# Cross-attention row sums by one VectorE instruction, five of eight scaled blocks on VectorE, and a longer run of waits ahead of ScalarE's loop

## The chip, the cores and the metric

The kernel runs on one core of one Trainium2 chip. The metric is device time in microseconds (us) of that core; less is better. Engines are called as in the profile: PE (TensorE matmul; its weight loads are PEld), DVE (VectorE), ACT (ScalarE), POOL (GpSimd) and SP (SyncE, here the issuer of most DMAs).

## What is computed

One block of a gated cross-attention transformer: 8 sequences of 256 tokens of width 256, a context of 64 tokens for each, 8 key/value groups with two query heads each of width 128, then a mixture of 8 experts (2 taken for each token) with a shared expert. Cut to what matters:

```python
def _gqa(q, k, v):
    scores = einsum('bsghd,btgd->bghst', q, k) / sqrt(128)
    p = softmax(scores, axis=-1)
    return einsum('bghst,btgd->bsghd', p, v)

ln_out = _ln(layernorm(x), ln_w, ln_b)                       # 8 x 256 x 256
q  = _ln(fp8_linear(ln_out, wq,  q_in_scale))                # 16 heads
k  = _ln(fp8_linear(ln_out, wk,  k_in_scale))                # 8 groups
v  =     fp8_linear(ln_out, wv,  v_in_scale)
qx = _ln(fp8_linear(ln_out, wqx, qx_in_scale))               # queries for the context
kx, vx = split(ctx @ w_kv_x.T); kx = _ln(kx)
cat = concat(_gqa(q, k, v), _gqa(qx, kx, vx))                # self and cross attention
x = x + tanh(g_xattn) * (fp8_round(cat / proj_smooth) @ wproj.T) * scales
z = layernorm(x)
x = x + tanh(g_ffn) * (top-2 experts of z, weighted, + shared expert of z)
```

`fp8_linear` divides its input by a vector (one for each of q, qx, k, v), rounds it to fp8 and multiplies.

## The kernel before

The work is cut into 64 steps: step n = 8 b + g is sequence b, group g. Each engine's program is written by hand as a list of `tick(b, g)`, and the engines meet only at semaphores (`done(engine, semaphore, step)` waits). A tick holds pieces of several steps, since a step's work is spread over six ticks: in tick n the engines project step n (`project_q`, `project_x`, `project_kv` on PE into the PSUM banks A0, A1 and T0), take the scores of step n-1 against its own sequence (`scores_self`, banks S1 and S0) and of step n-2 against the context (`scores_cross`, bank S0), and finish steps n-3 to n-5 (probabilities to fp16, transposed by DMA, times v, projected out into bank JB by `project_out`, line 549, the last PE work of a tick). Batch 0 (ticks 0 to 7) is written out, since the weights are prepared in it; batches 1 to 7 are one loop of eight ticks that runs seven times; behind it come five ticks that drain the steps, and then the experts. "Tick g" below is the tick with that g in a batch.

What the change touches:

- `exp_cross` (ACT, line 919): four exponentials of 128 rows x 64 columns for step n-2, each with `accum_out`, which gives the row's sum in `lsum`. The sums end in `sums` (DVE, line 1242), one reciprocal of all eight sums of a step, which POOL waits for in `normalise_px` and `normalise_p` (lines 1710 and 1717). The exponentials of the self scores (`exp_self`, line 908) have `accum_out` too.
- `front_scale`, on ACT (line 795) and on DVE (line 1108): once in a batch, in tick 2, the normalised rows of the next sequence, which PE has turned into bank A1 (`transpose_tokens`, line 432), are scaled to the four inputs of the projections, eight blocks of 128x256 (m = 0 to 7). ACT does four; DVE waits until ACT is done (`fr_ya`) and does the other four. PE may not write A1 again before both are done: in tick 3 `project_q` for the second half of the rows waits for `fr_ya` and `fr_yd` (line 456).
- The order of DVE's tick (lines 1303 to 1340): query read-outs (`read_q`, line 1220), sums of squares, variances, maxima, low parts, `maxima` of the two self scores, `sums`, and at the end what a batch has once: statistics of rows (ticks 0, 1 and 5), `front_scale` (tick 2), the clip (tick 3), the rounding (tick 7).
- `PLACE` (lines 42 and 1027): ACT executes that many equal waits, all long satisfied, ahead of tick 0, which only move the following instructions on in its program.

Of the kernel before, what the change touches and what calls it, by code (L numbers as in the profile page):

```python
# [11 lines left out]
ALU = mybir.AluOpType  # L12
ACT = mybir.ActivationFunctionType
AX = mybir.AxisListType

P = 128
B, S, SC, H = 8, 256, 64, 256
G, HPG, D = 8, 2, 128
NH = G * HPG
HC = H // P  # L20
# [18 lines left out]
PHASES = ((0, NE, 0, NT0), (NE, NT, NT0, NT1))  # L39
WORDS = ((0, -(-NT0 // 8)), (-(-NT0 // 8), -(-NT1 // 8)))  # L40
DL = 3
PLACE = 40
LATE = 6
FIN0 = 2 * (M0 // FS) - 1
EPS = 1e-5
# [29 lines left out]
def build(nc, x, wallT, wpT, w13T, w2e, s1T, s3T, s2, gateT, ctxT, vecs, scal, ident, rconst, rtri, out):  # L75
    ctx = ExitStack()
    with ctx:
        def sb(name, shape, dt):
            return ctx.enter_context(nc.sbuf_tensor(name, shape, dt))

        def sem(name):
            return ctx.enter_context(nc.semaphore(name))


        A0, A1, T0, T1, S0, S1, VB, JB = (ctx.enter_context(nc.psum_tensor(n, [P, 512], F32))
                                          for n in ("A0", "A1", "T0", "T1", "S0", "S1", "VB", "JB"))
# [11 lines left out]
        ysc = sb("ysc", [P, 8], F32)  # L98
        ybi = sb("ybi", [P, 8], F32)
# [31 lines left out]
        yq = zq[:, :, :, :].bitcast(BF16)  # L131
# [3 lines left out]
        ss = sb("ss", [P, 2, NU], F32)  # L135
        var = sb("var", [P, 2, NU], F32)
        rstd = sb("rstd", [P, 2, NU], F32)
        qT = sb("qT", [P, 2, 2, HPG, S], F32)
        kT = sb("kT", [P, 2, KT], F32)
        prob = sb("prob", [P, 2, ST, PJ, P], F32)  # L140
        probx = sb("probx", [P, 2, PJ, SC], F32)
        nmx = sb("nmx", [P, 2, 8], F32)
        lsum = sb("lsum", [P, 2, 8], F32)
        rl = sb("rl", [P, 2, 8], F32)
# [7 lines left out]
        cq = yb[:, :, :, :].bitcast(F16)  # L152
# [11 lines left out]
        def ffn_weights(flat):  # L164
# [80 lines left out]
        ld_pT = [sem("ld_pT0"), sem("ld_pT1")]  # L245
        a_q0, a_sq1, a_q1, a_sqk, a_v, a_vxh, a_kT, a_e0, a_e1, a_ex, a_ph, a_phx, a_core, a_xo = (
            sem("a_" + n) for n in "q0 sq1 q1 sqk v vxh kT e0 e1 ex ph phx core xo".split())
        d_v, d_vx, d_ssq, d_ss, d_varq, d_var, d_qT, d_qxT, d_m0, d_m1, d_mx, d_rl, d_pl, d_plx, d_clip, d_cq, d_x1, d_kx = (
            sem("d_" + n) for n in "v vx ssq ss varq var qT qxT m0 m1 mx rl pl plx clip cq x1 kx".split())
        g_rstdq, g_uq, g_rstd, g_u, g_normx, g_norm = (sem("g_" + n) for n in "rstdq uq rstd u normx norm".split())  # L250

        f_whi, f_wlo, f_lgm, f_lgr, f_lg, f_rt, f_ex, f_cw, f_m, f_rk, f_rkr, f_oh, f_tab, f_pick, f_idxm, f_idxr, f_idx, f_slot, \
# [10 lines left out]
        def done(eng, s, step):  # L263

            if isinstance(step, int) and step < 0:
                return
            eng.wait_ge(s, step + 1)

        def live(step, steps=STEPS):
            return not isinstance(step, int) or 0 <= step < steps  # L270
# [523 lines left out]
        def _(act):  # L794
            def front_scale(fb):

                done(act, fr_T, fb)
                done(act, fr_xk, fb - 1)
                for k in range(2):
                    for c in range(HC):  # L800
                        m = k * HC + c
                        last = nc.scalar.activation(yq[:, k, c, :], A1[:, c * S:(c + 1) * S], ACT.Identity,  # L802
                                                    bias=ybi[:, m:m + 1], scale=ysc[:, m:m + 1])
                last.then_inc(fr_ya, 1)

            def tail_high(tb):
# [4 lines left out]
            def scale(k):  # L811

                act.wait_ge(ld_w[k % 2], 16 * (k // 2 + 1))
                st_ = stage[:, k % 2, :, :]
                for c in range(HC):
                    nc.scalar.activation(st_[:, c, WV:WB], st_[:, c, WV:WB], ACT.Copy, scale=vec[:, C_INS + 6 + c:C_INS + 7 + c])
                nc.scalar.activation(st_[:, :, WVX:WV], st_[:, :, WVX:WV], ACT.Copy, scale=WSCALE).then_inc(w_scaled, 1)
# [25 lines left out]
            def tick(b, g):  # L843
                n0 = b * G + g
# [74 lines left out]
                def exp_cross(n, p):  # L919
                    done(act, d_mx, n)  # L920
                    done(act, d_plx, n - 2)
                    for j in range(PJ):
                        last = nc.scalar.activation(probx[:, p, j, :], S0[:, j * SC:(j + 1) * SC], ACT.Exp,  # L923
                                                    bias=nmx[:, p, 4 + j:5 + j], accum_out=lsum[:, p, 4 + j:5 + j])
                    last.then_inc(a_ex, 1)

                def turned(n, p, lag):
# [77 lines left out]
                if g == FRONT_G:  # L1005
                    front_scale(b + 1)
# [19 lines left out]
            scale(1)  # L1026
            for _ in range(PLACE):
                act.wait_ge(ld_ctx, 16)
# [50 lines left out]
        def _(dve):  # L1079
# [28 lines left out]
            def front_scale(fb):  # L1108

                done(dve, fr_ya, fb)  # L1110
                for k in range(2, 4):
                    for c in range(HC):
                        m = k * HC + c
                        last = nc.vector.tensor_scalar(yq[:, k, c, :], A1[:, c * S:(c + 1) * S], ysc[:, m:m + 1], ybi[:, m:m + 1],
                                                       ALU.mult, ALU.add)
                last.then_inc(fr_yd, 1)

            def front_clip(fb):
# [55 lines left out]
            def tick(b, g):  # L1174
                n0 = b * G + g

                def par(lag):
                    return (g - lag) % 2

                def maxima(n, p, k):  # L1180

                    o, s, r, j, w = ((S1, mm_s0, d_m0, 0, S), (S0, mm_s1, d_m1, ST, S), (S0, mm_sx, d_mx, 4, SC))[k]
                    rows = PJ if k == 2 else ST
                    done(dve, s, n)
                    if k == 2:
                        done(dve, a_ex, n - 2)
                    nc.vector.tensor_reduce(nmx[:, p, j:j + rows], o[:, 0:rows * w].rearrange("p (r w) -> p r w", w=w), AX.X,  # L1187
                                            ALU.max, negate=True).then_inc(r, 1)
# [50 lines left out]
                def variances_k(n, p):  # L1239
                    variances(n, p, slice(UK, NU), d_ss, g_rstd, d_var)  # L1240

                def sums(n, p):
                    done(dve, a_ex, n)
                    done(dve, g_norm, n - 2)
                    nc.vector.reciprocal(rl[:, p, :], lsum[:, p, :]).then_inc(d_rl, 1)

# [10 lines left out]
                def whole_out(n, p):  # L1257
                    clip_out(n, p)
                    round_out(n, p)
# [6 lines left out]
                if isinstance(n0, int) and n0 >= STEPS:  # L1266
                    if g == 0:
                        for k in (1, 0): read_q(n0 - 1, par(1), k)
                        whole_out(n0 - 5, par(5))
                        maxima(n0 - 2, par(2), 2)  # L1270
                        low_p(n0 - 3, par(3))
                        low_px(n0 - 3, par(3))
                        for k in range(2): maxima(n0 - 1, par(1), k)
                        sums(n0 - 2, par(2))
                        read_logits(0, 0, NE, A1)
                        done(dve, mm_kT, STEPS - 1)
                        best(0, 0, NE, 0)
                        maxima(n0 - 1, par(1), 2)
                        sums(n0 - 1, par(1))
                        low_p(n0 - 2, par(2))  # L1280
                        low_px(n0 - 2, par(2))
                        best(0, 0, NE, 1)
                        members(0, NE)
                    if g == 1:
                        whole_out(n0 - 5, par(5))
                        ffn_low(0)
                        low_p(n0 - 2, par(2))
                        low_px(n0 - 2, par(2))
                    if g == 2:
                        whole_out(n0 - 5, par(5))  # L1290
                        ffn_low(1)
                        ranks(0)
                        count_tiles(0)
                        shared_mul(0)
                    if g == 3:
                        for t in range(4): marks(t)
                        whole_out(n0 - 5, par(5))
                        shared_mul(1)
                        whole_out(n0 - 4, par(4))
                        shared_mul(2)  # L1300
                    return
# [23 lines left out]
                if live(n0): low_v(n0)  # L1325
                if live(n0): copy_x(n0, par(0))
                if live(n0 - 1): maxima(n0 - 1, par(1), 1)
                if live(n0 - 2): sums(n0 - 2, par(2))
                if between:
                    if isinstance(n0, int) and n0 == 0:  # L1330
# [44 lines left out]
            for m, c in ((ysc, C_LNW), (ybi, C_LNB)):  # L1375
                last = nc.vector.tensor_tensor(m[:, :].rearrange("p (k c) -> p k c", c=HC),
                                               rins[:, :].rearrange("p (k c) -> p k c", c=HC),
                                               vec[:, c:c + HC].rearrange("p (o c) -> p o c", o=1).to_broadcast([P, 4, HC]), ALU.mult)
# [25 lines left out]
            for k in range(2):  # L1404
                lo, hi = (w[:, :, :].rearrange("p c (b k n) -> p (c b) k n", k=2, n=SC)[:, :, k, :] for w in (ctx_lo, ctx_hi))
                last = nc.vector.tensor_tensor(lo, ctx_f.rearrange("p c (b n) -> p (c b) n", n=SC), hi, ALU.subtract)
# [459 lines left out]
```

## Time and profile before

| | us |
|---|---|
| time, median of 3 runs (lowest to highest) | 976.32 (974.04 to 977.44) |
| the profiled execution | 974.89 |
| its span, from the first to the last instruction | 973.0 |

| engine | busy, us of the span | share |
|---|---|---|
| PE | 826.2 | 85% |
| DVE | 800.3 | 82% |
| ACT | 755.6 | 78% |
| POOL | 733.3 | 75% |

The span has four stretches: to about 115 us batch 0 with the weights' preparation, to about 722 us the loop, to about 800 us the drain with the routing, and then the experts. Busy shares mix them, so the prediction reads the loop by itself. In a timeline each row is an instruction (or several merged) with its start, its duration, and in square brackets the idle time ahead of it with what ended it; instructions of one engine overlap by their ends, so what one costs its engine is the distance from its start to the next one's.

### The profile page before, as it was taken

To read this page: it belongs to the slowest core of one execution; us is meant where nothing else is said; L and a number is where in the kernel's file an instruction comes from. 1 tells how busy PE (TensorE), PEld (TensorE's weight loads), DVE (VectorE), ACT (ScalarE), POOL (GpSimd) and SP (SyncE) were. 2 spreads that over 40 slices of the span, in tenths; PEclk is the share of its full clock that TensorE was granted. 3 is DMA by queue.
4 is the path that set the end of the run, shared out by engine and by line. 5 is a ranking of instruction groups with operands and counts; after the bars stand their busy time and mean duration, and the time that the engine had idled before them with its cause. 6 is when DMAs were issued, how large, how long until landed. Compare 5 with 4: busy or idle time off the path is not lost.

```text
span 973.0 us, 21330 instructions
## 1 busy us (share of the span) xinstructions
PE 826.2 (85%) x6498; PEld 638.0 (66%) x6498; DVE 800.3 (82%) x1857; ACT 755.6 (78%) x2392; POOL 733.3 (75%) x570
## 2 busy tenths in 40 slices
PE   0376789999999999999999999999996488988186
PEld 0255468788787777778778787887873255656154
DVE  7899889989998988989899899899888877643147
ACT  3377789999999999999999999999996424444131
POOL 4498899899889989988998998998883344335533
PEclk9688799999999999999999999999997889999599
DMA  9421433234243242432432432432467224566333
GB/s 252 120 87 50 92 69 69 56 72 86 54 81 76 54 81 54 85 71 54 95 62 54 79 77 54 81 75 54 81 140 178 97 72 117 127 136 140 94 120 108
DMA packets 213837, 87.64 MB, mean 90 GB/s; under 512 B 190080, under 2 KB 207456, under 8 KB 213792
## 3 DMA queue, kind: packets, MB, share of 16 engines
q1 hardware_dynamic: 205936, 74.76, 34.5%
q0 software_dynamic: 7856, 12.33, 5.8%
q8 instruction: 23, 0.38, 0.2%
q14 instruction: 22, 0.18, 0.1%
HBM read 31.88 MB, written 10.22 MB: 43 GB/s over the span
## 4 chain that ended last, share of the span: by engine, by line
PE 36%; POOL 23%; DVE 16%; issue 13%; ACT 6%; DMA 3%; another core or an unknown queue 2%; POOLq 0%; DVEq 0%; SPq 0%; ACTq 0%
POOL rstd L1668 8%; POOL raw L1735 5%; PE A L424 4%; PE T L490 4%; PE A L425 4%; PE S L519 4%; POOL prob L1719 3%; DVE ss L1225 2%; PE S L507 2%; PE S L416 2%; DMA psrc<-w_lo 2%; POOL z L1675 2%; POOL z L1672 2%; ACT zq L802 1%
## 5 line engine op out<-in xcount | busy, mean ns | idle before, releaser
L1668 POOL TENSOR_TENSOR rstd<-var,mhalf 128x8 f32<-128x8 f32 (+1 forms) x128 | 198.6, 1567 | 61.6 <-DVE var L1234 61.1
L424 PE MATMUL A<-w_hi,xq 128*128 128x256 f16 (+1 forms) x1024 | 187.6, 249 | 34.9 <-DVE v_lo L1203 19.8
L425 PE MATMUL A<-w_lo,xq 128*128 128x256 f16 (+1 forms) x1024 | 187.6, 249 | 0.0
L1220 DVE TENSOR_SCALAR qT<-T,qmap 128x512 f32<-128x512 f32 x128 | 103.5, 809 | 56.8 <-PE T L490 56.6
L519 PE MATMUL S<-kT,qT 128*128 128x256 f32 x512 | 141.1, 400 | 7.2 <-ACT probx L923 4.2
L424 PEld LDWEIGHTS A<-w_hi,xq 128*128 128x128 f16 x1024 | 101.3, 99 | 46.7 <-issue 30.3
L915 ACT ACTIVATE prob<-S,nmx 128x256 f32<-128x256 f32 x256 | 121.7, 502 | 7.7 <-DVE nmx L1187 5.4
L519 PEld LDWEIGHTS S<-kT,qT 128*128 128x128 f32 x512 | 94.3, 194 | 47.8 <-ACT kT L904 25.3
L1735 POOL TENSOR_TENSOR raw<-raw,rstd 128x1024 f32<-128x1024 f32 x64 | 121.4, 1897 | 0.0
L1719 POOL TENSOR_TENSOR prob<-prob,rl 128x1024 f32<-128x1024 f32 x64 | 120.9, 1889 | 0.0
L1187 DVE TENSOR_REDUCE nmx<-S 128x2 f32<-128x512 f32 (+1 forms) x192 | 113.3, 590 | 4.2 <-PE S L519 3.5
L425 PEld LDWEIGHTS A<-w_lo,xq 128*128 128x128 f16 x1024 | 101.4, 99 | 7.6
L1795 POOL DMA_INDIRECT w_lo<-zd,w_lo x46 | 44.8, 973 | 63.9 <-PE VB L737 29.1
L490 PE MATMUL T<-idt,raw 128*128 128x128 f32 x512 | 80.6, 282 | 6.9 <-POOL raw L1735 6.3
L875 ACT ACTIVATE raw<-A 128x512 f32<-128x512 f32 x128 | 81.6, 637 | 4.8 <-PE A L425 4.8
L923 ACT ACTIVATE probx<-S,nmx 128x64 f32<-128x64 f32 x256 | 77.7, 336 | 9.5 <-DVE nmx L1187 9.5
L1192 DVE SCALAR_TENSOR_TENSOR psrc<-prob,psrc 128x1024 f16<-128x1024 f32 x64 | 78.1, 1220 | 1.8 <-ACT psrc L939 1.8
L1225 DVE TENSOR_REDUCE ss<-sq 128x8 f32<-128x1024 f32 x64 | 77.4, 1209 | 0.0
L868 ACT ACTIVATE sq<-A 128x512 f32<-128x512 f32 x128 | 72.1, 639 | 3.7 <-PE A L425 3.7
L549 PE MATMUL JB<-wp,yb 128*128 128x256 f16 x512 | 67.2, 275 | 5.7 <-DVE yb L1255 5.7
L490 PEld LDWEIGHTS T<-idt,raw 128*128 128x128 f32 x512 | 60.2, 144 | 16.7 <-POOL raw L1735 14.7
L939 ACT ACTIVATE psrc<-prob 128x1024 f16<-128x1024 f32 x64 | 67.8, 1060 | 1.4 <-POOL prob L1719 1.4
(255 smaller groups left out, 2436.1 us busy)
## 6 DMA issues: line engine op xcount, KB each, us to landing
stage<-wallT SPq DMA_DIRECT2D x8, 1024.0 KB, 5.1
yd<-pT SPq DMA_DIRECT2D x46, 128.0 KB
wp<-wpT POOLq DMA_DIRECT2D x1, 2048.0 KB, 30.6
zd<-zr SPq DMA_DIRECT2D x8, 256.0 KB, 2.4
out<-xs SPq DMA_DIRECT2D x8, 256.0 KB
xs<-x SPq DMA_DIRECT2D x1, 1792.0 KB, 20.5
raw<-w13T SPq DMA_DIRECT2D x2, 704.0 KB, 5.0
sq<-w13T SPq DMA_DIRECT2D x2, 704.0 KB, 4.2
```

What stands on the lines that cost most here:

```text
L424: nc.tensor.matmul(o, l, w_hi[:, c, col:col + n], start=(c == 0), stop=False)
L425: last = nc.tensor.matmul(o, l, w_lo[:, c, col:col + n], start=False, stop=(c == HC - 1))
L490: last = nc.tensor.transpose(o[:, h * S + t * P:h * S + (t + 1) * P], raw[:, p, UQ + t * 2 * HPG + k * HPG + h, :], idt[:, :])
L519: last = nc.tensor.matmul(o[:, t * S:(t + 1) * S], qT[:, p, 0, h, t * P:(t + 1) * P], kT[:, p, 0:S], start=True, stop=True)
L875: last = nc.scalar.activation(raw[:, p, u, :], o, ACT.Copy)
L915: last = nc.scalar.activation(prob[:, p, :, j, :], o[:, t * S:(t + 1) * S].rearrange("p (k s) -> p k s", s=P), ACT.Exp, bias=nmx[:, p, j:j ...
L1187: nc.vector.tensor_reduce(nmx[:, p, j:j + rows], o[:, 0:rows * w].rearrange("p (r w) -> p r w", w=w), AX.X, ALU.max, negate=True).then_inc ...
L1220: nc.vector.tensor_scalar(qT[:, p, k, :, :].rearrange("p h s -> p (h s)"), o[:, :], qmap[:, 2 * k:2 * k + 1], qmap[:, 2 * k + 1:2 * k + 2] ...
L1225: nc.vector.tensor_reduce(ss[:, p, 0:UK], sq[:, p, 0:UK, :], AX.X, ALU.add).then_inc(d_ssq, 1)
L1668: return nc.gpsimd.tensor_tensor(dst, src, mhalf[:, 0:n], ALU.pow)
L1719: nc.gpsimd.tensor_tensor(prob[:, p, :, :, :], prob[:, p, :, :, :], rl[:, p, 0:PJ].rearrange("p (o j i) -> p o j i", o=1, i=1).to_broadcas ...
L1735: nc.gpsimd.tensor_tensor(raw[:, p, 0:UK, :], raw[:, p, 0:UK, :], rstd[:, p, 0:UK].rearrange("p (u o) -> p u o", o=1).to_broadcast([P, UK, ...
```

## The change

ACT's exponentials of the cross scores lose `accum_out`. In its place DVE gets `sums_x`, one `tensor_reduce` of `probx` (128 rows, 4 x 64 columns) into the four sums, directly ahead of `sums`; the reciprocal now waits for that reduce through a new semaphore `d_sumx` (an engine's own result) and for `a_e1`, the end of the self exponentials. ACT scales three of the eight blocks, DVE five. `PLACE` goes from 40 to 88. The rest of the diff are the three other calls of `sums_x`, one in the loop's tick and two in the drain.

```diff
+SCALED_ON_ACT = 3
-PLACE = 40
+PLACE = 88
...
 def front_scale(fb):                                  # ACT
     done(act, fr_T, fb)
     done(act, fr_xk, fb - 1)
-    for k in range(2):
-        for c in range(HC):
-            m = k * HC + c
-            last = nc.scalar.activation(yq[:, k, c, :], A1[:, c * S:(c + 1) * S], ACT.Identity, ...)
+    for m in range(SCALED_ON_ACT):
+        k, c = divmod(m, HC)
+        last = nc.scalar.activation(yq[:, k, c, :], A1[:, c * S:(c + 1) * S], ACT.Identity, ...)
     last.then_inc(fr_ya, 1)
...
 for j in range(PJ):                                   # ACT, exp_cross
     last = nc.scalar.activation(probx[:, p, j, :], S0[:, j * SC:(j + 1) * SC], ACT.Exp,
-                                bias=nmx[:, p, 4 + j:5 + j], accum_out=lsum[:, p, 4 + j:5 + j])
+                                bias=nmx[:, p, 4 + j:5 + j])
...
 def front_scale(fb):                                  # DVE
     done(dve, fr_ya, fb)
-    for k in range(2, 4):
-        for c in range(HC):
-            m = k * HC + c
-            last = nc.vector.tensor_scalar(yq[:, k, c, :], ...)
+    for m in range(SCALED_ON_ACT, 4 * HC):
+        k, c = divmod(m, HC)
+        last = nc.vector.tensor_scalar(yq[:, k, c, :], ...)
     last.then_inc(fr_yd, 1)
...
+def sums_x(n, p):
+    done(dve, a_ex, n)
+    nc.vector.tensor_reduce(lsum[:, p, 4:8], probx[:, p, :, :], AX.X, ALU.add).then_inc(d_sumx, 1)
+
 def sums(n, p):
-    done(dve, a_ex, n)
+    done(dve, d_sumx, n)
+    done(dve, a_e1, n)
     done(dve, g_norm, n - 2)
     nc.vector.reciprocal(rl[:, p, :], lsum[:, p, :]).then_inc(d_rl, 1)
...
 if live(n0 - 1): maxima(n0 - 1, par(1), 1)            # DVE, tick
+if live(n0 - 2): sums_x(n0 - 2, par(2))
 if live(n0 - 2): sums(n0 - 2, par(2))
```

## Rows read from the trace of the kernel before

**Rows 1.** Waits, 155 to 722 us: engine line <- releaser: us in total, times, longest

```profile
PE A L424 <- DVE zq L1114: 5.9, 7, 0.8
PE T L490 <- POOL raw L1735: 5.4, 14, 0.4
PEld S L519 <- ACT kT L904: 19.9, 48, 0.4
DVE zq L1114 <- ACT zq L802: 1.7, 7, 0.2
POOL rstd L1668 <- DVE var L1234: 50.0, 34, 2.6
```

**Rows 2.** Busy time in one turn of the loop: PE, PEld, DVE, ACT, POOL, clock

```profile
320.00:402.00 82.00, 80.25 (x651) 64.90 (x649) 74.24 (x166) 80.48 (x269) 74.22 (x59) 1.00 0.36 69
```

**Rows 3.** Timeline of PE: the last work of ticks 2, 3 and 4

```profile
422.63 1.04 PE L549 MATMUL JB<-wp,yb 128*128 128x256 f16 x8
...
433.66 1.04 PE L549 MATMUL JB<-wp,yb 128*128 128x256 f16 x8
...
443.57 1.04 PE L549 MATMUL JB<-wp,yb 128*128 128x256 f16 x8
```

**Rows 4.** Timeline of a plain tick around the end of project_kv, ACT and PE

```profile
458.40 0.28 ACT L886 ACTIVATE vx_hi<-T 128x128 f16<-128x128 f32 x1
458.46 0.22 PE L425 MATMUL A<-w_lo,xq 128*128 128x128 f16 x1
458.72 0.38 ACT L890 ACTIVATE sq<-A 128x256 f32<-128x256 f32 x1
```

**Rows 5.** Timeline of ACT: cross exponentials in a plain tick

```profile
451.04 0.33 ACT L923 ACTIVATE probx<-S,nmx 128x64 f32<-128x64 f32 x1
451.23 0.22 ACT L923 ACTIVATION_READ_ACCUMULATOR probx<-S,nmx 128x1 f32 x1
451.33 0.33 ACT L923 ACTIVATE probx<-S,nmx 128x64 f32<-128x64 f32 x1
```

**Rows 6.** Groups by line and shape: busy us, mean ns of one | idle before

```profile
L923 ACT ACTIVATION_READ_ACCUMULATOR probx<-S,nmx 128x1 f32 x256 | 59.1, 231 | 0.0
L1225 DVE TENSOR_REDUCE ss<-sq 128x8 f32<-128x1024 f32 x64 | 77.4, 1209 | 0.0
L1229 DVE TENSOR_REDUCE ss<-sq 128x3 f32<-128x384 f32 x64 | 34.2, 534 | 0.0
L1187 DVE TENSOR_REDUCE nmx<-S 128x4 f32<-128x256 f32 x64 | 26.2, 410 | 0.0
```

**Rows 7.** Timeline from tick 2 into tick 3: the scaled blocks, ACT, DVE and PE

```profile
421.85 2.00 ACT L802 ACTIVATE zq<-A,ybi,ysc 128x256 bf16<-128x256 f32 x4
423.46 0.18 DVE L1245 RECIPROCAL rl<-lsum 128x8 f32<-128x8 f32 x1
423.89 1.90 DVE L1114 TENSOR_SCALAR zq<-A,ysc,ybi 128x256 bf16<-128x256 f32 x4 [0.24 <-ACT zq L802]
425.70 0.80 DVE L1220 TENSOR_SCALAR qT<-T,qmap 128x512 f32<-128x512 f32 x1
425.93 0.27 PE L424 MATMUL A<-w_hi,xq 128*128 128x256 f16 x1 [0.84 <-DVE zq L1114]
```

**Rows 8.** Timeline of tick 1: the query read-out, and PE's next write of its bank

```profile
404.03 0.81 DVE L1220 TENSOR_SCALAR qT<-T,qmap 128x512 f32<-128x512 f32 x1
405.14 0.27 PE L416 MATMUL T<-w_hi,ctx_hi 128*128 128x256 f16 x1
```

**Rows 9.** Timeline of ACT: its first work behind the run of waits

```profile
26.94 0.60 ACT L875 ACTIVATE raw<-A 128x512 f32<-128x512 f32 x1 [4.33 <-PE A L425]
```

**Rows 10.** Waits of the whole span, ACT among the experts

```profile
ACT prob L1039 <- remote: 16.9, 2, 9.4
```

**Rows 11.** DMA: instruction packets of 300 to 500 us; a small issue's time to landing

```profile
q14 instruction: 1, 0.01, 0.0%
...
scl<-scal SPq DMA_DIRECT2D x1, 4.0 KB, 2.3
```

More of the change, by code:

```diff
@@ L247, in build @@
             sem("a_" + n) for n in "q0 sq1 q1 sqk v vxh kT e0 e1 ex ph phx core xo".split())
-        d_v, d_vx, d_ssq, d_ss, d_varq, d_var, d_qT, d_qxT, d_m0, d_m1, d_mx, d_rl, d_pl, d_plx, d_clip, d_cq, d_x1, d_kx = (
-            sem("d_" + n) for n in "v vx ssq ss varq var qT qxT m0 m1 mx rl pl plx clip cq x1 kx".split())
+        d_v, d_vx, d_ssq, d_ss, d_varq, d_var, d_qT, d_qxT, d_m0, d_m1, d_mx, d_rl, d_pl, d_plx, d_clip, d_cq, d_x1, d_kx, d_sumx = (
+            sem("d_" + n) for n in "v vx ssq ss varq var qT qxT m0 m1 mx rl pl plx clip cq x1 kx sumx".split())
         g_rstdq, g_uq, g_rstd, g_u, g_normx, g_norm = (sem("g_" + n) for n in "rstdq uq rstd u normx norm".split())
@@ L798, in front_scale @@
                 done(act, fr_xk, fb - 1)
-                for k in range(2):
-                    for c in range(HC):
-                        m = k * HC + c
-                        last = nc.scalar.activation(yq[:, k, c, :], A1[:, c * S:(c + 1) * S], ACT.Identity,
-                                                    bias=ybi[:, m:m + 1], scale=ysc[:, m:m + 1])
+                for m in range(SCALED_ON_ACT):
+                    k, c = divmod(m, HC)
+                    last = nc.scalar.activation(yq[:, k, c, :], A1[:, c * S:(c + 1) * S], ACT.Identity,
+                                                bias=ybi[:, m:m + 1], scale=ysc[:, m:m + 1])
                 last.then_inc(fr_ya, 1)
@@ L1110, in front_scale @@
                 done(dve, fr_ya, fb)
-                for k in range(2, 4):
-                    for c in range(HC):
-                        m = k * HC + c
-                        last = nc.vector.tensor_scalar(yq[:, k, c, :], A1[:, c * S:(c + 1) * S], ysc[:, m:m + 1], ybi[:, m:m + 1],
-                                                       ALU.mult, ALU.add)
+                for m in range(SCALED_ON_ACT, 4 * HC):
+                    k, c = divmod(m, HC)
+                    last = nc.vector.tensor_scalar(yq[:, k, c, :], A1[:, c * S:(c + 1) * S], ysc[:, m:m + 1], ybi[:, m:m + 1],
+                                                   ALU.mult, ALU.add)
                 last.then_inc(fr_yd, 1)
@@ L1273, in tick @@
                         for k in range(2): maxima(n0 - 1, par(1), k)
+                        sums_x(n0 - 2, par(2))
                         sums(n0 - 2, par(2))
@@ L1278, in tick @@
                         maxima(n0 - 1, par(1), 2)
+                        sums_x(n0 - 1, par(1))
                         sums(n0 - 1, par(1))
```

## Prediction

> **What bounds the kernel now.** I read the busy table by stretches first, then the waits of the loop alone, then the timelines of PE, ACT, DVE and POOL side by side for one turn of it. In a turn ACT and PE are both busy some 98% [rows 2], and a change that takes work from ACT looks like a gain. The question is which of the two waits for the other. In a plain tick, which lasts 9.91 us (433.66 to 443.57 [rows 3]), PE works without a named pause; only a weight load waits 0.41 us for ACT's key maps ahead of the self scores, 48 times in the loop [rows 1], most of it behind the matmul that is still running. The key maps stand in ACT's program behind `square_k`, `copy_k` and `high_p`, and that run of four begins when PE's `project_kv` is done. [rows 4] show it: the last projection matmul ends at 458.68 and `square_k` starts 0.04 us later; ACT's instruction before it ends at 458.68 as well, and where nothing holds ACT the next one starts before that, as in [rows 5], where the exponential at 451.33 starts 0.12 us before the read ahead of it ends. So ACT waits for PE there, then PE for ACT's run, and nothing that the change takes away lies in that run: the cross exponentials come behind the key maps, and the scaled blocks too. ACT's high share is a share of small slacks, not of a bound.
>
> What a turn loses beyond eight plain ticks is in the ticks with something extra. Tick 3 lasts 11.03 us (422.63 to 433.66 [rows 3]), 1.12 more than a plain one, and PE's longest named wait of the loop is in it: 0.84 us for DVE's scaled blocks, seven times, 5.9 us [rows 1, 7]. POOL's normalised queries are late for PE twice in a turn by 0.38 us, 14 times in all [rows 1].
>
> At this point of tick 2 DVE is the late engine. ACT's four blocks end at 423.85 and DVE starts its four at 423.89, yet DVE itself had arrived only 0.24 us earlier [rows 7]: from its second query read-out on it had no idle time in this tick. So the chain there is DVE's tick, its four blocks, PE; ACT adds a quarter of a microsecond.
>
> **The change, part by part.**
>
> Cross exponentials without accumulator. It removes 256 accumulator reads [rows 6]: 24 in batch 0 (six ticks of four), 32 in each of the seven turns, 8 in the drain. Their durations sum to 59.1 us, but from an exponential's start to its read is 0.19 us and from the read to the next exponential 0.10 [rows 5]: ACT gets 0.10 back for each, 0.39 in a tick, some 25 us over the kernel. The Trainium skill (Perfetto Trace Analysis, "Summary: the profiler window per engine type") has an ACT row last until its write is acknowledged; durations that overlap the next row's start, as here, agree with it. None of it is on the path: ACT will stand longer ahead of `square_k` and ahead of the self exponentials, which wait for DVE's maxima.
>
> One reduce on DVE. The trace has no such instruction with this source; the nearest are the two sums of squares, 534 ns for 384 columns and 1209 for 1024 [rows 6], a line with 1.05 ns a column, which gives 0.40 us at 256, and the maximum over 128x256 from PSUM with 0.41. I take 0.40; the ends are 0.33 (what would be left of it when the next instruction overlaps its end) and 1.21 (the large one). The reciprocal now waits for the reduce to land, 0.04 us more (as from ACT's end at 423.85 to DVE's start at 423.89 [rows 7]). Queued behind this wait are the statistics, blocks, clip and rounding at a tick's end, then the next tick's query read-outs; POOL's normalising waits for the reciprocal too, but POOL is then still busy with the queries' rows, and nowhere in the loop is the reciprocal among what it waits for [rows 1]: covered by that work. The other new wait, on the self exponentials of step n-2, was met a tick earlier.
>
> Where does DVE's 0.45 us go? In plain ticks DVE then stands idle until PE has the next queries turned: nothing. In ticks 0, 1 and 5 the statistics already run up to the read-out. In tick 1 the read-out starts at 404.03, ends at 404.84, and PE overwrites its bank at 405.14 [rows 8], so 0.30 of the 0.45 is covered and PE is held by 0.15 to 0.3 us. PE comes that much later to the next tick's transposes, where it waits 0.38 us for POOL, which runs on from earlier work [rows 1]: absorbed. So is the hold in tick 6 (a second such wait); in tick 2 PE's transposes wait for POOL's rows. Without these covers it would be up to 0.3 us three times a turn, 6 us. In batch 0, where POOL's weight work ends DVE's stalls, I take nothing, from 0 to 2.7 us (six ticks of 0.45).
>
> Five blocks on DVE, three on ACT. A block costs DVE 0.45 us (423.89 to 425.70 for four) and ACT about the same (2.00 for four) [rows 7], and the two run one after the other. By itself the move would cost nothing. With the reduce it does, for ACT is no longer last: it starts 0.39 us earlier and has one block less, so it ends about 0.84 us earlier, at 423.0, while DVE arrives later. The sum for tick 2: reduce from 423.46 to 423.86, reciprocal from 423.90 to about 424.04, five blocks of 0.45 and the tail of the last, end at 426.4 in place of 425.79. PE's wait grows by 0.6 us, from 0.84 to about 1.4, and the whole of tick 3 moves with it. Seven turns: **4.2 us**. Bounds: with the reduce hidden, a block's 0.45 less the 0.24 of idle time, 7 x 0.2 = 1.4 us; with a reduce of 1.21 us, 7 x 1.4 = 9.9 us. The blocks of the first rows, ahead of tick 0, only move from one engine to the next: nothing.
>
> The longer run of waits. ACT reaches its first work of tick 0 at 26.94 us after 4.33 us of idle time that PE ended [rows 9], and the 40 waits lie in it. So 48 more cost nothing up to 0.05 us each (88 in 4.33); no row has a wait alone. If 40 fill the whole gap, 0.11 each, ACT is 5.2 us later; half of that at most reaches the path, since ACT waits for DVE soon after. I take nothing, from 0 to 2.6. In the drain two reduces stand on the path and ACT's 0.39 comes off ahead of each: nothing.
>
> Sum: 974.89 + 4.2 = 979.1 us for an execution like the profiled one, which lies 1.4 us under the median of 976.32; against that median 980.5. I forecast **980 us**, 0.4% slower.
>
> **The rivals.**
>
> *POOL's waits take it back*, no change. PE's 0.6 us in tick 3 would be absorbed by its two later waits for POOL. For it: those waits are 0.76 us a turn. Against: POOL itself waits for DVE's variances in most ticks, up to 2.6 us [rows 1], right behind tick 3, so it is set back with the rest. About 976 us.
>
> *ACT is the bound after all*, faster. If PE's hold on the key maps came from ACT's whole tick, 0.39 us would come off each of some 64: 976 - 25 = 951 us. For it: 98% busy [rows 2], and PE loads wait 48 times for key maps [rows 1]. Against: the late start of `square_k` [rows 4]; and no more could come off than those waits hold, 19.9 us in the loop, which gives 956. I give both as one case, 951 to 956.
>
> *ACT's stand among the experts moves*, faster. ACT stands twice, for 16.9 us in all, for something the trace can't name [rows 10]; the change moves its later instructions by some twenty. If the stand falls away: 980 - 17 = 963 us. Nothing shows that it hangs on the place of the code.
>
> *A loop is fetched anew in each turn*, slower. Before, one instruction packet came in 200 us, two and a half turns, for all engines but PE [rows 11]: the loops stay where they are. ACT's loop would start 22 instructions later (48 waits more, 24 reads and 2 blocks less ahead of it) and end 11 earlier (32 reads and a block less in it), inside the range it had; DVE's grows by some 17. Should a turn wait for a fetch, seven times 2.3 us (a small transfer's time to landing [rows 11]): 980 + 16 = 996 us. The Trainium skill (Runtime: NRT & Kernel Launch, "Instruction fetch mechanics") says that a taken branch whose target lies outside the two 16 KiB blocks of code at hand waits for a fetch; by that rule a loop that comes to lie across a third block would pay in every turn. The trace of before shows no such turn, so it keeps a small chance, mostly through DVE's longer loop.
>
> **How the numbers follow.** Forecast 0.60; POOL takes it back 0.20; ACT the bound 0.07; the stand moves 0.06; fetch 0.07. A measurement of this kernel can tell 0.3%, 2.9 us, from no change: above 979.2 it is slower, below 973.4 faster. Of the forecast's own spread (977.7 to 986.2 by its bounds) a fifth lies under 979.2, and the near cases can miss either way. Slower 0.57, same 0.28, faster 0.15. The range that leaves out no more than 2 in 10: 973 to 988.
>
> **What would show it.** Right: in the loop DVE no longer waits for ACT's blocks, PE's wait for DVE's blocks grows from 0.84 to about 1.4 us, tick 3 lasts 11.6 us, plain ticks stay at 9.91, ACT's busy time falls by tens of microseconds with nothing gained. Wrong: a plain tick under 9.8 us (ACT was the bound), a wait of PE that stays at 0.84, a reduce far from 0.40 us, gaps at the loops' turns, or another stand among the experts.

## The result, and the profile after

| | before | changed |
|---|---|---|
| median, us | 973.47 | 980.49 |
| lowest to highest of 32 runs each | 965.05 to 978.11 | 976.48 to 985.53 |
| the profiled execution (its span) | 974.89 (973.0) | 980.3 (978.5) |

The ratio is 1.0078, 95% interval 1.0063 to 1.0093: the changed kernel is 0.8% slower, some 7 us. Its page first: busy time by engine, and the instruction packets of all engines but PE.

```profile
span 978.5 us, 21164 instructions
...
PE 828.3 (85%) x6498; PEld 636.6 (65%) x6498; DVE 818.8 (84%) x1930; ACT 733.5 (75%) x2127; POOL 733.2 (75%) x570
...
q14 instruction: 21, 0.17, 0.1%
```

ACT's busy time was 755.6 us before and DVE's 800.3: 22 us came off ACT, 18.5 went onto DVE, and the span grew by 5.5. The waits of the loop (155 to 722 us; columns as in [rows 1]) say at which places:

```profile
ACT prob L915 <- DVE nmx L1186: 16.5, 61, 0.5
PEld S L520 <- ACT kT L904: 19.4, 47, 0.4
PE A L425 <- DVE zq L1113: 9.6, 7, 1.4
PEld T L417 <- DVE qT L1219: 4.2, 14, 0.3
PE T L491 <- POOL raw L1742: 2.9, 14, 0.2
```

Against [rows 1]: PE's wait for DVE's scaled blocks rose from 5.9 to 9.6 us, PE's weight load now waits 14 times for DVE's query read-out, its wait for POOL fell from 5.4 to 2.9, and DVE's wait for ACT's blocks is gone. The load's wait for ACT's key maps stayed (19.9 to 19.4), and the time taken off ACT stands as a wait ahead of its self exponentials (first row).

The timeline from tick 2 into tick 3, ACT, DVE and PE, answers to [rows 7]:

```profile
423.98 1.55 ACT L802 ACTIVATE zq<-A,ybi,ysc 128x256 bf16<-128x256 f32 x3
425.96 0.40 DVE L1243 TENSOR_REDUCE lsum<-probx 128x4 f32<-128x256 f32 x1
426.39 0.20 DVE L1249 RECIPROCAL rl<-lsum 128x8 f32<-128x8 f32 x1
426.51 2.30 DVE L1113 TENSOR_SCALAR zq<-A,ysc,ybi 128x256 bf16<-128x256 f32 x5
428.96 0.27 PE L425 MATMUL A<-w_hi,xq 128*128 128x256 f16 x1 [1.37 <-DVE zq L1113]
```

ACT ends at 425.53, DVE comes to the blocks 0.98 us later and takes 2.30 us for five. PE, which needs them, waits 1.37 us. The end of each tick by the start of PE's output product (ticks 0 to 4, as in [rows 3]):

```profile
393.90 1.04 PE L550 MATMUL JB<-wp,yb 128*128 128x256 f16 x8
404.08 1.04 PE L550 MATMUL JB<-wp,yb 128*128 128x256 f16 x8
414.23 1.04 PE L550 MATMUL JB<-wp,yb 128*128 128x256 f16 x8
425.13 1.04 PE L550 MATMUL JB<-wp,yb 128*128 128x256 f16 x8
436.68 1.04 PE L550 MATMUL JB<-wp,yb 128*128 128x256 f16 x8
446.59 1.04 PE L550 MATMUL JB<-wp,yb 128*128 128x256 f16 x8
```

Tick 3 lasts 11.55 us (11.03 before), the plain tick 4 still 9.91. Tick 1 lasts 10.15 (9.91 before, 401.65 to 411.56), tick 2 10.90 (11.07 before, from there to 422.63 [rows 3]): what tick 1 loses, tick 2 gives back but for 0.07. Ticks 6 and 7 do the same, 10.15 and 10.34 for 9.91 and 10.51. Tick 1 in detail, DVE and PE, to be read with [rows 8]:

```profile
404.89 0.41 DVE L1243 TENSOR_REDUCE lsum<-probx 128x4 f32<-128x256 f32 x1
...
406.94 1.65 DVE L1219 TENSOR_SCALAR qT<-T,qmap 128x512 f32<-128x512 f32 x2
...
407.80 0.28 PE L417 MATMUL T<-w_hi,ctx_hi 128*128 128x256 f16 x1
...
416.35 0.66 PE L491 MATMUL T<-idt,raw 128*128 128x128 f32 x4 [0.21 <-POOL raw L1742]
```

DVE's first read-out starts at 406.94, 2.86 us after the output product of tick 0 at 404.08; before it was 2.38 (401.65 and 404.03). PE's next write of that bank is 0.23 us later than before on the same scale (407.80, so 3.72, for 3.49), and one tick on PE's wait for POOL is 0.21 in place of 0.38.

So the account of the two profiled executions can be read off the output product: at the ends of tick 2 and tick 7 of the loop's first turn, at the loop's end and at the drain's end (and ticks 0 and 1 in the middle, for the paragraphs above), before

```profile
175.34 1.04 PE L549 MATMUL JB<-wp,yb 128*128 128x256 f16 x8
...
226.60 1.04 PE L549 MATMUL JB<-wp,yb 128*128 128x256 f16 x8
...
401.65 1.04 PE L549 MATMUL JB<-wp,yb 128*128 128x256 f16 x8
411.56 1.04 PE L549 MATMUL JB<-wp,yb 128*128 128x256 f16 x8
...
721.20 1.04 PE L549 MATMUL JB<-wp,yb 128*128 128x256 f16 x8
...
763.59 1.04 PE L549 MATMUL JB<-wp,yb 128*128 128x256 f16 x8
```

and in the changed kernel

```profile
175.87 1.04 PE L550 MATMUL JB<-wp,yb 128*128 128x256 f16 x8
...
227.73 1.04 PE L550 MATMUL JB<-wp,yb 128*128 128x256 f16 x8
...
726.26 1.04 PE L550 MATMUL JB<-wp,yb 128*128 128x256 f16 x8
...
770.11 1.05 PE L550 MATMUL JB<-wp,yb 128*128 128x256 f16 x8
```

Batch 0 and the first three ticks of the loop: +0.53. From there to the loop's end: 726.26 - 175.87 against 721.20 - 175.34, +4.53. Drain: +1.46. Experts to the end of the span: -1.02. Together 5.5. A turn is the sixth part of the stretch that begins at 226.60 (227.73): 82.43 us before, 83.09 changed.

### The profile page after: what moved, and what is told of

Its sections match the earlier page's. It is cut to its first block, busy times and chain, and to the rows that moved or that the text cites. A ratio compares the mean times of both kernels' runs of the same rounds, so it can differ in the third digit from the quotient of the medians.

```text
span 978.5 us, 21164 instructions
## 1 busy us (share of the span) xinstructions
PE 828.3 (85%) x6498; PEld 636.6 (65%) x6498; DVE 818.8 (84%) x1930; ACT 733.5 (75%) x2127; POOL 733.2 (75%) x570
## 4 chain that ended last, share of the span: by engine, by line
PE 35%; DVE 21%; POOL 21%; issue 18%; ACT 2%; DMA 2%; another core or an unknown queue 0%; POOLq 0%; DVEq 0%; SPq 0%; ACTq 0%
POOL rstd L1675 9%; POOL raw L1742 5%; PE T L491 4%; PE A L425 4%; PE A L426 4%; PE S L520 3%; DVE ss L1224 3%; PE S L508 2%; DVE zq L1113 2%; PE S L417 2%; POOL z L1682 2%; PE S L419 2%; POOL z L1679 2%; PE S L418 2%; PE JB L550 1%
## 5 line engine op out<-in xcount | busy, mean ns | idle before, releaser
L1675 POOL TENSOR_TENSOR rstd<-var,mhalf 128x8 f32<-128x8 f32 (+1 forms) x128 | 196.3, 1550 | 62.7 <-DVE var L1233 62.2
L520 PE MATMUL S<-kT,qT 128*128 128x256 f32 x512 | 139.1, 395 | 6.5 <-ACT probx L923 3.3
L915 ACT ACTIVATE prob<-S,nmx 128x256 f32<-128x256 f32 x256 | 119.4, 481 | 21.1 <-DVE nmx L1186 19.9
L508 PE MATMUL S<-kT,qT 128*128 128x64 f32 x512 | 67.6, 275 | 1.1 <-ACT prob L915 1.1
```

Of the source, the lines that this page charges most:

```text
L508: last = nc.tensor.matmul(S0[:, k * SC:(k + 1) * SC], qT[:, p, 1, h, t * P:(t + 1) * P], kT[:, p, S:KT], start=True, stop=True)
L520: last = nc.tensor.matmul(o[:, t * S:(t + 1) * S], qT[:, p, 0, h, t * P:(t + 1) * P], kT[:, p, 0:S], start=True, stop=True)
L915: last = nc.scalar.activation(prob[:, p, :, j, :], o[:, t * S:(t + 1) * S].rearrange("p (k s) -> p k s", s=P), ACT.Exp, bias=nmx[:, p, j:j ...
L1675: return nc.gpsimd.tensor_tensor(dst, src, mhalf[:, 0:n], ALU.pow)
```

## Experiments

Two theories. Mine: ACT is not the bound, and what the change costs is the place at which DVE's five blocks end, plus little. The rivals: ACT is the bound, and the gain is lost elsewhere; the moved block costs its 0.45 us; the 48 waits cost time at the start, or the place of ACT's loop matters. The first four kernels take one part each, with `PLACE` at 40 where the waits are not the part.

**e1: no sums at all.**

```diff
-                bias=nmx[:, p, 4 + j:5 + j], accum_out=lsum[:, p, 4 + j:5 + j])
+                bias=nmx[:, p, 4 + j:5 + j])
...
+nc.vector.memset(lsum[:, :, 4:8], 1.0)
```

> The kernel before without the accumulators of the cross exponentials and with no reduce in their place; the four cross sums of each step are set to 1 once, so they are left out. Four blocks on ACT, four on DVE, 40 waits. Theory of the prediction (ACT is not the bound; only its arrival at the scaled blocks counts): ACT ends its blocks 0.39 us earlier in tick 2, DVE starts its four right behind the reciprocal, 0.24 us earlier; PE's wait for them falls from 0.84 to 0.6 us, a turn from 82.4 to 82.2 us, plain ticks stay at 9.91: the time falls by 7 x 0.24 = 1.7 us. Rival, ACT is the bound: 0.39 us off each tick, a plain tick of about 9.5 us, a turn of 79.3, the time 16 to 25 us lower.

988.58 us, ratio 1.0173 (1.0140 to 1.0206): 17 us slower, which no theory had. Work was only taken away.

**e2: the blocks alone.**

```diff
+SCALED_ON_ACT = 3        # the kernel before else, accumulators and PLACE = 40 kept
```

> The kernel before with three blocks on ACT and five on DVE; accumulators kept, no reduce, 40 waits. Theory (two engines one after the other, the later start decides): ACT's three blocks end at 423.4 by the times of the trace of before, DVE is free at 423.6 and its five take 2.3 us instead of 1.9, so they end 0.1 us later than before: PE's wait 0.84 to about 0.94, a turn 82.4 to 82.5, the time +0.7 us. Rival, the block itself costs: 0.45 us a turn, +3.2 us.

971.22 us, ratio 0.9988 (0.9963 to 1.0013): no difference. A turn lasts 82.52 us, as worked out, and the wait of PE is near the 0.94 expected:

```profile
PE A L425 <- DVE zq L1113: 6.5, 7, 0.9
```

**e3: the reduce alone.**

```diff
-SCALED_ON_ACT = 3        # the changed kernel else
+SCALED_ON_ACT = 4
-PLACE = 88
+PLACE = 40
```

> The changed kernel with four blocks on ACT and four on DVE, and 40 waits: only the accumulators are traded for the reduce. Theory: DVE starts its four blocks 0.12 us later than before (reduce 0.43 less the 0.24 idle and less ACT's earlier end), PE's wait 0.84 to about 0.96; ticks 1 and 6 each lose 0.24 and get 0.18 back in ticks 2 and 7 from PE's wait for POOL, as in the changed kernel: a turn of 82.4 + 0.12 + 0.12 = 82.7, the time +1.7 us. Rival, nothing is absorbed: +0.43 us in each of three ticks of a turn, +9 us.

1000.73 us, ratio 1.0294 (1.0255 to 1.0333): 29 us slower, far from either.

**e4: the waits alone.**

```diff
-PLACE = 40               # the kernel before else
+PLACE = 88
```

> The kernel before with PLACE at 88. Theory: the 48 waits more lie in ACT's idle time ahead of tick 0, whose first squares start where PE lets them (26.9 us); turns of 82.4 us as before, the time within 0.5 us of the kernel before. Rival, ACT is late at the start by the length of the waits: up to 5 us later at the first tick, half of it in the time (+2.6); rival, the loop's code stands worse or better: a changed turn, or ACT's stand of 16 us among the experts gone (-16).

990.81 us, ratio 1.0194 (1.0162 to 1.0226). Three kernels of four are 17 to 29 us slower, two of them without the reduce and one with nothing changed but the number of waits. In all three the time goes at one place (in e1 and e3 for 17.7 and 17.9 us, six times each). The timeline of ACT in e4, at the end of one turn and the beginning of the next:

```profile
229.60 0.20 ACT L915 ACTIVATION_READ_ACCUMULATOR prob<-S,nmx 128x1 f32 x1
232.86 0.84 ACT L948 ACTIVATE yb<-T,rsm 128x256 bf16<-128x256 f32 x2 [3.06 <-issue]
```

ACT stands for 3.06 us ahead of the first instruction of the loop's body, for nothing that the profile names. The waits of the loop of e4 (155 to 722 us) and its instruction packets from 300 to 500 us, as in [rows 11], tell how often and what comes in:

```profile
ACT yb L948 <- issue: 18.3, 6, 3.2
...
PE T L490 <- ACT yb L948: 15.7, 6, 2.7
```

```profile
q14 instruction: 14, 0.11, 0.2%
```

Six stands, one at each return to the loop's head, 18.3 us; PE takes 15.7 of them as waits for the bank that ACT reads out there. In 200 us 14 instruction packets come in where the kernel before has 1 [rows 11] and the changed kernel 1 as well; in e4 three come in from 227 to 234 us, around the stand shown, and two from 234 to 311. So ACT's loop is fetched anew in each turn in e1, e3 and e4, and not in the other three. What sets them apart is where the loop stands in ACT's program. I counted it in the built programs, in which two of the repeated waits share one instruction (the pages agree: 21330 instructions before, 21354 in e4):

| kernel | ACT's loop, first to last instruction | turn, us | packets, 300 to 500 us |
|---|---|---|---|
| before | 334 to 692 | 82.43 | 1 |
| changed | 332 to 657 | 83.09 | 1 |
| e2 | 332 to 689 | 82.52 | 1 |
| e1 | 310 to 636 | 85.35 | 14 |
| e3 | 310 to 636 | 86.02 | 15 |
| e4 | 358 to 716 | 85.69 | 14 |

The next four kernels were made to test that theory, and to see the parts again with the loop in its place.

**e5: e3 with the waits.**

```diff
-PLACE = 40               # e3 else
+PLACE = 88
```

> The kernel of e3 with 88 waits in place of 40: four blocks on ACT, four on DVE, accumulators traded for the reduce. In the built program two of the waits share an instruction, so ACT's loop begins at its instruction 334 in place of 310 (before: 334; e4: 358) and ends at 660 (before: 692; e1 and e3: 636; e4: 716). New theory: the stand of 3 us at each turn of e1, e3 and e4 is a fetch of ACT's loop, which depends on where the loop stands; from 334 to 660 it stands inside the place it had before. Then no stand, instruction packets back from 52 to about 21, a turn of 82.7 us as in the expectation of e3, and the time +1.7 us against before. Rival, the stand comes from the missing accumulators or the reduce: packets stay at 52, turns of about 85.6 us, the time as in e3, 29 us over before.

973.93 us, ratio 1.0041 (1.0023 to 1.0059). The stand is gone and the packets are back at

```profile
q14 instruction: 1, 0.01, 0.0%
```

Between e3 and e5 only the number of waits differs, and 2.5% of the time. The turn is 82.64 us, as expected; the time is +4.0 us against before (2.2 to 5.7 by the interval) where 1.7 was expected. The seven turns give 1.4 of it and the drain 0.55 (below); where the other 2 come from isn't shown, and the profiled execution of e5, with a span of 971.2 us, hasn't got them.

**e6: e1 with the waits.**

```diff
-PLACE = 40               # e1 else
+PLACE = 88
```

> The kernel of e1 (no accumulators, no reduce, the cross sums left out) with 88 waits: ACT's loop at 334 to 660 like in e5. Theory of the prediction, ACT is not the bound: plain ticks 9.91 us, DVE starts its blocks 0.24 to 0.36 us earlier, a turn of 82.1 us (e1's tick 3 was 10.67 in place of 11.02), the time 1.7 to 2.5 us under before. Rival, ACT is the bound: a turn of about 79 us, the time 16 to 25 us under before.

967.84 us, ratio 0.9964 (0.9942 to 0.9985). The turn is 82.07 us, 0.36 less, all of it in tick 3 (10.66), which is DVE's earlier start on the blocks. A plain tick (432.53 to 442.44) is still 9.91 us:

```profile
432.53 1.04 PE L549 MATMUL JB<-wp,yb 128*128 128x256 f16 x8
442.44 1.04 PE L549 MATMUL JB<-wp,yb 128*128 128x256 f16 x8
```

Taking 256 accumulator reads from ACT, with nothing put in their place, is worth 3.5 us (1.5 to 5.6 by the interval), and none of it by making a plain tick shorter. ACT is not the bound.

**e7: longer waits still.**

```diff
-PLACE = 88               # the changed kernel else
+PLACE = 140
```

> The changed kernel with 140 waits in place of 88: ACT's loop from 358 to 683. It begins where that of e4 began, but ends 33 instructions earlier. Theory, a turn is fetched again only when the loop reaches past one of two boundaries (the start must lie above one between 310 and 332, the end below one between 692 and 716): no stand, turns of 83.1 us, the time that of the changed kernel, +0.8% against before, plus at most 1 us for the longer run of waits. Rival, the start of the loop alone decides and 332 to 334 is the only good place: a stand of 3 us in six turns, about +18 us more, 2.7% over before.

976.96 us, ratio 1.0068 (1.0045 to 1.0092), as the changed kernel; turn 83.12 us, one packet. Its loop begins at 358, where that of e4 began, but ends at 683 and not at 716. So the beginning alone does not decide, and 26 more instructions of waiting cost nothing that shows.

**e8: ACT takes five blocks.**

```diff
-SCALED_ON_ACT = 3        # the changed kernel else
+SCALED_ON_ACT = 5
```

> The changed kernel with five blocks on ACT and three on DVE (ACT's loop from 336 to 663). Theory: ACT has the time that the accumulators took, and DVE is the late engine. By the times of the changed kernel's trace ACT's five blocks run from 423.98 to 426.43, DVE is done with the reciprocal at 426.51 and its three blocks end at 427.91 in place of 428.81: PE's wait 1.37 to about 0.5 us, tick 3 10.7 us, a turn of 82.2 us, 6 us under the changed kernel and 0 to 2 us under the kernel before. Rival, ACT's later exponentials are then late for PE: the 0.9 us come back as ACT's wait in tick 3, a turn of 83 us, no difference to the changed kernel.

973.04 us, ratio 1.0025 (1.0003 to 1.0047): 5 us under the changed kernel, though still over the kernel before. The blocks did what was worked out, but another wait came in (waits of the loop, 155 to 722 us):

```profile
PE A L425 <- DVE zq L1113: 3.4, 7, 0.5
...
PEld T L491 <- issue: 2.0, 7, 0.3
```

PE's wait fell to 0.5 us, but tick 3 lasts 10.90 us, not 10.66 as in e6 with the same wait. Seven loads of the next transposes are 0.3 us late; ACT, now with two blocks more, reads that bank out 0.9 us later. That ACT's read-out is what they wait for is not named by the row; e10 takes one block back.

**e9: the changed kernel without its waits.**

```diff
-PLACE = 88               # the changed kernel else
+PLACE = 40
```

> The changed kernel with PLACE back at 40, its two other parts kept: ACT's loop from 308 to 633. Theory (the place decides, e3 to e7): a stand of about 3 us at six turns, some 50 instruction packets in place of 21, turns of about 86 us, the time 2.7 to 3.6% over before, that is 18 to 27 us over the changed kernel. Rival, the 48 waits cost and bring nothing, as the prediction had it: the time of the changed kernel, 0.8% over before.

1003.14 us, ratio 1.0300 (1.0272 to 1.0329), with ACT's loop at 308 to 633 and again

```profile
ACT yb L948 <- issue: 17.8, 6, 3.0
```

The turn is 86.86 us, 3.77 more than with 88 waits: 22.6 us over six turns. The stand itself is 3.0; the rest is lost around it, in ticks 0 and 1 of some turns.

**e10: in tick 2 the sum behind the blocks.**

```diff
-SCALED_ON_ACT = 3        # the changed kernel else
+SCALED_ON_ACT = 4
...
+late = between and g == FRONT_G
-if live(n0 - 2): sums_x(n0 - 2, par(2))
-if live(n0 - 2): sums(n0 - 2, par(2))
+if live(n0 - 2) and not late: sums_x(n0 - 2, par(2))
+if live(n0 - 2) and not late: sums(n0 - 2, par(2))
...
 if g == FRONT_G: front_scale(b + 1)
+if live(n0 - 2) and late: sums_x(n0 - 2, par(2))
+if live(n0 - 2) and late: sums(n0 - 2, par(2))
```

> The changed kernel with four blocks on ACT, four on DVE, and in tick 2 alone the reduce and the reciprocal behind DVE's blocks in place of ahead of them (ACT's loop 334 to 660). Theory, DVE's chain ahead of the blocks decides: by the times of e8's trace ACT's four blocks end at 424.7 and DVE's four run from 424.8 to 426.7, as early as its three there; PE's wait 0.5 us; ACT is not late as in e8, whose tick 3 was 0.24 longer than its wait explains, so tick 3 is 10.66 us, a turn 82.2 us (e8: 82.45, changed: 83.1). The time 0 to 1 us under e8. Rival, POOL then waits for the reciprocal 0.8 us longer and PE for POOL: a turn of 82.5 or more.

971.84 us, ratio 0.9985 (0.9961 to 1.0010). This version beats the changed kernel by some 9 us and can't be told from the kernel before. The turn is 82.22 us, tick 3 10.66. Against e5, which differs from it only in where tick 2's sum stands, that is 0.42 us a turn less. POOL does wait for the reciprocal, but it has the time (waits of the loop of e10):

```profile
POOL probx L1722 <- DVE rl L1249: 6.3, 7, 0.9
...
PE A L425 <- DVE zq L1113: 3.4, 7, 0.5
...
PE T L491 <- POOL raw L1745: 2.9, 14, 0.2
```

**e11: the sums of ticks 0 and 5 put off as well.**

```diff
-late = between and g == FRONT_G              # e10 else
+late = between and g in (0, FRONT_G, 5)
...
 if live(n0 - 1): read_q(n0 - 1, par(1), 1)
+if live(n0 - 3) and between and g in (1, 6): sums_x(n0 - 3, par(3))
+if live(n0 - 3) and between and g in (1, 6): sums(n0 - 3, par(3))
```

> e10, and the reduce and reciprocal of ticks 0 and 5 put off into ticks 1 and 6, behind DVE's first query read-out there. Theory, the 0.24 us that ticks 1 and 6 lose come from the reduce ahead of that read-out: these ticks fall from 10.15 back to 9.91, ticks 2 and 7 go from 10.90 and 10.34 back to 11.08 and 10.52 less what POOL takes; a turn of 82.1 us, the time within 0.3% of the kernel before, lower rather than higher. Rival, POOL gets the reciprocal 1 us later and stands for it: ticks 1 or 2 longer, a turn of 82.5 us or more.

1012.15 us, ratio 1.0380 (1.0339 to 1.0420). The rival came true, far beyond its price: a turn of 88.06 us. Ticks 1 and 6, which were to fall to 9.91 us, last 10.46, and ticks 2 and 7 last 12.3 to 14.2. The waits of the loop of e11:

```profile
POOL probx L1724 <- DVE rl L1249: 29.1, 20, 2.1
PEld T L491 <- POOL raw L1747: 28.3, 22, 2.0
...
PE T L491 <- POOL raw L1747: 22.3, 13, 1.7
```

Here POOL has no time to spare: it stands up to 2.1 us for the reciprocal and PE up to 1.7 us for POOL. In the trace of before POOL works from 398.17 us, in tick 0, to 427.58, in tick 3, with no idle time named, and only then stands 2.60 us for DVE's variances. The same move was free in tick 2, right ahead of that stand.

## Why the prediction came out, and where its steps missed

The forecast was 980 us and slower, and 980.49 was measured, but that it fits to 0.5 us is luck: two errors of some 3 us cancel in it. The base of 976.32, the median of three runs, lay 2.9 us over the median of 32; and the change costs 7.0 us by the medians (6.1 to 9.1 by the interval of the ratio) where 4.2 was worked out.

**ACT is not the bound: right.** Plain ticks stayed at 9.91 us and the wait for the key maps stayed; e6 took the accumulators away alone and gained 3.5 us in place of the 16 to 25 of the rival. The busy time that ACT lost, 22 us, was slack but for tick 3, where e6 is 0.36 us shorter.

**The reduce: right.** It takes 0.40 us (row of 425.96; taken 0.40), the reciprocal's wait behind it is short (426.39), and it is hidden in plain ticks.

**The blocks: right in mechanism and size.** PE's wait grew from 0.84 to 1.37 us (said: about 1.4), tick 3 from 11.03 to 11.55 (said: 11.6); seven times 0.53 is 3.7 us. e2 shows that the moved block alone costs nothing (82.52 for 82.43), e5 that the reduce alone costs 0.2 us a turn; together they cost 0.66, mainly because the 0.24 us that DVE waited before can be used only once.

**Ticks 1 and 6: held as said, absorbed only in part.** The hold is 0.24 us (said: 0.15 to 0.3). "Absorbed" was too much: 0.17 to 0.19 of it come back in ticks 2 and 7, since PE's wait for POOL falls only from 0.38 to 0.21. That leaves 0.12 to 0.13 us a turn, 0.9 us in all.

**Batch 0 and the drain: put at nothing.** The +0.53 up to the loop's first turn can't be laid to the change: the same product starts at 176.75 us in e3 and 175.66 in e5, and the other way round at 174.71 in e9 and 175.87 in the changed kernel, though each pair differs only in its waits. The drain is a miss: its +1.46 comes again in e7 and e9 (43.83 and 43.84 us, 43.85 in the changed kernel). Of that, e5, whose drain has the same reduces, shows 0.55 (722.90 to 765.84 us, 42.94 against 42.39 before). e6, with neither the reduces nor the cross exponentials' accumulators, takes 42.03: the two reduces cost 0.91 there and ACT's shorter exponentials gave back 0.36, so the one did not cover the other. Of the other 0.9, TensorE's clock is 0.77. Of the twelve 128x512 products that PE runs behind a wait of 2.33 us for DVE, eight fall into this stretch of the changed kernel (PE and clock as in [rows 2]):

```profile
760.50:763.80 3.30, 3.30 (x8) 0.51 0.89 345
```

and in the same stretch of e5, behind a wait of 2.90 us, all twelve and more:

```profile
757.14:760.44 3.30, 3.30 (x16) 1.00 0.89 343
```

The granted clock is 0.51, the lower of the two levels (1.2 GHz), against 1.00 (2.4 GHz), and the next output product starts 40.24 us behind the loop's end, not 39.47. The stretch is low in e7 and e9 too, but also in e3 and e4, which keep four blocks on DVE, and full in before, e2, e5, e8 and e10; so it is not the fifth block that lowers it, and what does isn't shown. The loop (seven turns of 0.66, 4.6 us) and the drain make 6 of the 7.0 us; what the medians have beyond that stays open, as the part behind the drain differs by several us between executions (below).

**The longer run of waits: the price was right, the purpose was missed.** The waits cost nothing, as e7 shows with 52 more. But the prediction had the change move the loop's beginning by 22 instructions later and its end by 11 earlier, "inside the range it had"; in the built program it is 2 earlier and 35 earlier, since two waits share an instruction. The conclusion, that no turn is fetched anew, held; the count behind it did not, and with it the view that the 48 waits are an edit by themselves. DVE's loop, which was to grow by some 17, grew by 9 instructions a turn in the trace, eight reduces and a block. The 48 waits stand in for the 24 accumulator reads and 2 blocks that left ACT's program ahead of the loop. Without them the same change costs 3.0% in place of 0.8% (e9). The rival of the fetch was the mechanism of four experiments (e1, e3, e4, e9), through the place of ACT's loop and not through DVE's longer one; its price of 2.3 us a turn was low, as the stand alone is 3.0.

The Trainium skill (Runtime: NRT & Kernel Launch, "Instruction fetch mechanics") has a taken branch wait for a fetch when its target is outside the code at hand; the stands of e4 at the loop's head with packets coming in agree with that, 18.3 us for six. Its size of block does not fit: 14 packets carried 0.11 MB, some 8 KB each, in place of 16 KiB. With blocks of 256 instructions no boundary lets the loop of the kernel before (334 to 692) lie in two blocks and makes those of e1 (310 to 636) and e4 (358 to 716) reach into three. With boundaries 384 instructions apart, all kernels fit: one boundary between 310 and 332, the other between 692 and 716. That is an inference from these positions; the boundaries themselves were not seen. By the Trainium skill's count of 256 instructions to 16 KiB (the same section), 384 would be three packets of 8 KB, an estimate.

**The other rivals.** POOL's waits took back 0.35 us a turn of what ticks 1 and 6 lost, and nothing of tick 3. The stand among the experts did not go: it is one wait of 16.5 us now, two of 16.9 us in all before [rows 10]. It is 8.8 us in e7 and 6.7 in e10, whose experts' code is the same, so one profile can't say whether it moves with the place of the code.

```profile
ACT prob L1039 <- remote: 16.5, 1, 16.5
```

## What to carry to other kernels

Time taken from an engine with 98% busy time is worth next to nothing (3.5 us of 970 in e6) where its small waits show that another engine sets the tick; the same work given to an engine that is late even once a turn is paid there, and putting it behind the late step (e10) gave back what splitting the blocks anew (e8) gave only in part. Before work is put off, look at who waits for its result in each tick, not in one: e10 and e11 are the same move. And a loop has a place: after any edit that adds or removes instructions ahead of it or in it, compare the instruction packets of a few turns and look for a stand at the loop's head, or an edit will be judged by 20 us that are not its own.

## What the runs showed of the hardware

A loop of 326 to 359 instructions on ACT either stays at hand (1 instruction packet in 200 us) or is fetched anew in each turn (14 or 15 packets, a stand of some 3 us), and 24 instructions more or less ahead of it are enough to go from the one to the other, in either direction.

The part behind the drain is less steady than the loop. In the changed kernel and in e7, whose only difference is the waits, the gate's first product starts, in this order, at

```profile
808.21 0.17 PE L417 MATMUL JB<-gate_hi,stage 128*128 128x8 f16 x1
```

```profile
808.78 0.17 PE L417 MATMUL JB<-gate_hi,stage 128*128 128x8 f16 x1
```

and the spans end 170.3 and 164.0 us later (at 978.5 and 972.8). Turns agree between these two to 0.03 us. TensorE's clock can differ in the drain too: the same products ran for 3.30 us at 0.51 of the full clock in the changed kernel and at 1.00 in e5. A change in the loop is better read from the loop's ticks than from two spans.
